# Where the second operand of a multiply is read, in an attention-and-FFN kernel: PSUM or an SBUF copy

**Trace summary.** One profiled execution on the slowest core, in us unless ns is written; L12 is line 12 of the kernel. 1 busy time (PEld: TensorE's weight loads), 2 busy tenths in 40 slices (PEclk: granted clock), 3 DMA queues, 4 the chain that ended last, 5 costly groups with the idle time before them and its releaser, 6 DMA issues.

```text
span 218.6 us, 3702 instructions; the slowest of 8 cores (213.4 to 218.6 us)
## 1 busy us (share of the span) xinstructions
PE 169.0 (77%) x1426; PEld 124.3 (57%) x1426; DVE 179.1 (82%) x270; ACT 118.1 (54%) x180; POOL 115.0 (53%) x99
## 2 busy tenths in 40 slices
PE   0570968299697989992699988985996554999994
PEld 0220935057444544461589876874884544888884
DVE  0759469999999899998998796899998799997434
ACT  2141344764345591048867979329988470229750
POOL 0014492049793599944388878636662075256200
PEclk9997699959969999899589999999999585699999
DMA  5999977561570875009977999649602477001021
GB/s 115 273 271 313 292 240 181 177 253 36 174 270 3 189 292 193 0 6 322 324 279 241 315 303 302 260 155 363 259 0 64 196 218 298 0 9 45 27 73 50
DMA packets 9473, 40.34 MB, mean 185 GB/s; under 512 B 1394, under 2 KB 3826, under 8 KB 5744
## 3 DMA queue, kind: packets, MB, share of 16 engines
q1 hardware_dynamic: 9456, 40.11, 56.8%
HBM read 37.49 MB, written 1.05 MB: 176 GB/s over the span
## 4 chain that ended last, share of the span: by engine, by line
DVE 39%; PE 28%; DMA 16%; issue 6%; SPq 5%; ACT 3%; POOL 2%; DVEq 0%; ACTq 0%
PE work L1274 11%; DVE am L762 11%; DMA raw<-in_wgu 11%; PE work L1244 7%; DMA raw<-in_wgu_last 5%; PE slots L1129 4%; DVE ws L779 3%; DVE region L998 2%; DVE region L873 2%; DVE region L1044 2%; PE work L1177 2%; PE slots L1122 2%; DVE region L1050 1%; DVE region L845 1%; DVE M L840 1%
## 5 line engine op out<-in xcount | busy, mean ns | idle before, releaser
L762 DVE TENSOR_REDUCE am<-raw 128x2 f32<-128x2048 f32 (+2 forms) x28 | 67.1, 2396 | 11.0 <-DMA raw<-in_wgu 8.1
L501 POOL TENSOR_SCALAR raw<-raw,rw 128x1024 f32<-128x1024 f32 x43 | 47.7, 1122 | 35.5 <-DVE rw L785 35.5
L584 ACT ACTIVATE wT<-slots 128x1024 bf16<-128x1024 f16 x43 | 41.0, 1036 | 13.7 <-PE slots L1122 13.7
L1244 PE MATMUL work<-region,wT 128*128 128x256 bf16 (+1 forms) x352 | 40.8, 274 | 0.0
L1244 PEld LDWEIGHTS work<-region,wT 128*128 128x128 bf16 (+1 forms) x352 | 34.3, 99 | 4.0 <-issue 0.2
L1122 PE MATMUL slots<-ident,raw 128*128 128x128 f16 x344 | 24.9, 227 | 8.0 <-ACT ident L669 5.1
L1274 PE MATMUL work<-region 128*128 128x128 bf16 x352 | 26.6, 235 | 5.3 <-DVE region L1050 5.3
L1122 PEld LDWEIGHTS slots<-ident,raw 128*128 128x128 f16 x344 | 21.9, 102 | 14.3 <-DMA const<-in_const 5.9
L1274 PEld LDWEIGHTS work<-region 128*128 128x128 bf16 x352 | 22.9, 105 | 8.8 <-DVE region L1050 5.7
L584 ACT ACTIVATE region<-slots 128x1024 bf16<-128x1024 f16 (+1 forms) x26 | 23.0, 955 | 8.1 <-PE slots L1129 8.1
L622 ACT ACTIVATE region<-work 128x512 f32<-128x512 f32 x22 | 12.9, 596 | 21.2 <-PE work L1136 16.1
(11 more groups left out here) (113 smaller groups left out, 253.0 us busy)
## 6 DMA issues: line engine op xcount, KB each, us to landing
raw<-in_wgu SPq DMA_DIRECT2D x21, 1024.0 KB, 9.4
raw<-in_wd SPq DMA_DIRECT2D x6, 1376.0 KB, 7.8
region<-in_wd SPq DMA_DIRECT2D x2, 1376.0 KB, 10.1
region<-in_ctx SPq DMA_DIRECT2D x2, 512.0 KB, 11.1
xl<-in_x SPq DMA_DIRECT2D x4, 256.0 KB, 6.7
region<-region SPq DMA_DIRECT2D x4, 256.0 KB, 6.0
out<-xl SPq DMA_DIRECT2D x7, 128.0 KB, 1.8
region<-in_w_rms SPq DMA_DIRECT2D x1, 512.0 KB, 6.3
```

What stands on the lines that cost most here:

```text
L501: pool.tensor_scalar(raw_gu(u)[:, g, :], raw_gu(u)[:, g, :], rw[:, u, g:g + 1], LOW_MAGIC, ALU.mult, ALU.add).then_inc(rounded_by_pool, 1)
L584: act.activation(out_ap, src, ACT.Copy, bias=-HALF_MAGIC).then_inc(slot_free, 1)
L762: dve.tensor_reduce(am[:, u, 0:n], src, AX_X, ALU.max, apply_absolute_value=True).then_inc(row_max_done, 1)
L1244: mm = pe.matmul(bank[0:n, g * L:(g + 1) * L], w, qT[:, k, :], start=(k == 0), stop=(k == NK - 1))
```

**Timings so far.**

- time, median of 3 runs: 224.67 us
- the profiled execution's span, slowest core: 218.6 us (all cores 213.4 to 218.6)
- busy: PE / VectorE / ScalarE / GpSimd: 77% / 82% / 54% / 53%
- chain that ended last: VectorE / PE / DMA: 39% / 28% / 16%
- VectorE multiply of 128 x 1024 with one operand in PSUM (L820), mean: 1220 ns
- the same size with both in SBUF (L873), in the chain at 57.53 us: 1.22 us
- GpSimd's key products of h = 1 (L525, two of 128 x 1024): from 75.56 us, 5.64 us
- ScalarE's copy of "rb" (L734): from 176.04 us, 0.38 us
- granted clock of TensorE at 180 to 184, 184 to 187, 187 to 189.4, 189.4 to 194.7 us: 0.50, 0.50, 0.50, 0.96

**Task.**

```python
q, k = heads(layernorm(x)), heads(ctx)               # 8 heads of 128 columns
corr = ifft(fft(q) * conj(fft(k))).real              # over the 256 positions
w, idx = top_k(corr, 11); w = softmax(w)
attn = sum(w_i * take(ctx, min(idx_i + pos, L - 1)))
x = x + tanh(g_x) * attn
h0 = rmsnorm(layernorm(x)) * w_rms
q1, s = round(h0 / s), max|h0| / 127                 # one scale for each token
gate, up = q1 @ round(Wg/wsg).T * s * wsg, q1 @ round(Wu/wsu).T * s * wsu
h = silu(gate) * up                                  # 256 x 2752
q2, s2 = round(h / s2), max|h| / 127
x = x + tanh(g_f) * (q2 @ round(Wd/wsd).T * s2 * wsd)
```

**Patch.** For each half h, the last two of the four weight spectra are no longer copied to SBUF by ScalarE; VectorE's two multiplies in `weighted` read them in PSUM, and VectorE gives their banks free afterwards. For the down stage the inverse token scales are not copied either; VectorE reads them in PSUM. GpSimd no longer multiplies a part of `hid`: VectorE scales all 22 row blocks of both token tiles, where it had scaled 13 of the first and 10 of the second, and the bounds of the parts move.

```diff
-SPLIT_ROWS = [13, 10]
-ROUNDED = [(0, 0, 4), (0, 4, 8), (0, 8, SPLIT_ROWS[0]), (0, SPLIT_ROWS[0], NI),
-           (1, 0, SPLIT_ROWS[1]), (1, SPLIT_ROWS[1], NI)]
+ROUNDED = [(0, 0, 4), (0, 4, 8), (0, 8, 14), (0, 14, NI), (1, 0, 11), (1, 11, NI)]
...
 # GpSimd, key_products and held_products
-                    pool.tensor_tensor(KS[h][:, k], KS[h][:, k], WS[h][:, 0], ALU.mult).then_inc(key_prod_done, 1)
+                    pool.tensor_tensor(KS[h][:, k], KS[h][:, k], WS[h], ALU.mult).then_inc(key_prod_done, 1)
...
 # GpSimd, down stage
-            wait_emptied(pool, "rb")
-            for t in range(NT):
-                c = slice(t * P, (t + 1) * P)
-                rest = hid[:, SPLIT_ROWS[t]:NI, c]
-                pool.tensor_tensor(rest, rest, rb[:, c].unsqueeze(1).broadcast_to([P, NI - SPLIT_ROWS[t], P]),
-                                   ALU.mult).then_inc(scaled_by_pool, 1)
...
 # ScalarE
-                    for i in range(4):
-                        empty(WS[h][:, i // 2, i % 2, :], "wf", h, i)
+                    for i in range(2):
+                        empty(WS[h][:, i, :], "wf", h, i)
...
-            act.activation(rb, full(act, "rb")[:, 0:L], ACT.Copy).then_inc(freed("rb"), 1)
...
 # VectorE, weighted
-                for i in range(4):
-                    wait_emptied(dve, "wf", h, i)
                 dve.wait_ge(u_swapped[h], 64)
+                for i in (2, 3):
+                    full(dve, "wf", h, i)
+                b = work_use("wf", h, 2)[0]
+                spectrum = work[:, b:b + 2, :]
                 for k in range(2):
-                    dve.tensor_tensor(S1[h][:, k], US[h][:, k], WS[h][:, 1], ALU.mult).then_inc(weighted_done, 1)
+                    dve.tensor_tensor(S1[h][:, k], US[h][:, k], spectrum, ALU.mult).then_inc(weighted_done, 1)
+                dve.wait_ge(weighted_done, 2 * (h + 1))
+                for i in (2, 3):
+                    dve.sem_inc(freed("wf", h, i), 1)
...
 # VectorE, down stage
-            wait_emptied(dve, "rb")
-            scaled = 0
-            for t, g0, g1 in ROUNDED:
+            scales = full(dve, "rb")[:, 0:L]
+            for n, (t, g0, g1) in enumerate(ROUNDED):
                 c = slice(t * P, (t + 1) * P)
-                if g0 < SPLIT_ROWS[t]:
-                    mine = hid[:, g0:g1, c]
-                    dve.tensor_tensor(mine, mine, rb[:, c].unsqueeze(1).broadcast_to([P, g1 - g0, P]),
-                                      ALU.mult).then_inc(scaled_by_vector, 1)
-                    scaled += 1
-                    dve.wait_ge(scaled_by_vector, scaled)
-                else:
-                    dve.wait_ge(scaled_by_pool, t + 1)
-                dve.tensor_scalar(q2[:, g0:g1, c], hid[:, g0:g1, c], MAGIC, -MAGIC, ALU.add, ALU.add).then_inc(hidden_rounded, 1)
+                part_of = hid[:, g0:g1, c]
+                dve.tensor_tensor(part_of, part_of, scales[:, c].unsqueeze(1).broadcast_to([P, g1 - g0, P]),
+                                  ALU.mult).then_inc(hidden_scaled, 1)
+                dve.wait_ge(hidden_scaled, n + 1)
+                if n == len(ROUNDED) - 1:
+                    dve.sem_inc(freed("rb"), 1)
+                dve.tensor_scalar(q2[:, g0:g1, c], part_of, MAGIC, -MAGIC, ALU.add, ALU.add).then_inc(hidden_rounded, 1)
```

More of the change, by code:

```diff
@@ L236, in program @@
         US = [quarters(part(2 * D)) for _ in range(2)]
-        PT, S1_0, WS_0 = (quarters(part(2 * D)) for _ in range(3))
+        PT, S1_0 = (quarters(part(2 * D)) for _ in range(2))
         folds = part(2 * D)
         qf, kf = halves(folds[:, 0:D]), halves(folds[:, D:2 * D])
-        S1, WS = [S1_0, PT], [WS_0, quarters(folds)]
+        S1, WS = [S1_0, PT], [halves(part(D)), halves(folds[:, 0:D])]
         qn = halves(part(D))
@@ L262, in program @@
         gs = [part(2 * L).rearrange("p (i l) -> p i l", i=2) for _ in range(2)]
-        mx, sbc, rb = part(L), part(L), part(L)
+        mx, sbc = part(L), part(L)
         dg = part(L).rearrange("p (t k) -> p t k", t=NT)
@@ L353, in program @@
         hidden_diag_done = sem("hidden_diag_done")
-        scaled_by_pool = sem("scaled_by_pool")
-        scaled_by_vector = sem("scaled_by_vector")
+        hidden_scaled = sem("hidden_scaled")
         hidden_rounded = sem("hidden_rounded")
@@ L531, in held_products @@
                     pool.wait_ge(weighted_done, 2 * h + k + 1)
-                    pool.tensor_tensor(US[h][:, k], US[h][:, k], WS[h][:, 0], ALU.mult).then_inc(held_prod_done, 1)
+                    pool.tensor_tensor(US[h][:, k], US[h][:, k], WS[h], ALU.mult).then_inc(held_prod_done, 1)
             pool.memset(minus_half[:, :], -0.5).then_inc(set_up, 1)
```

**Outcome.** New time over old: 0.9557, so faster.

The changed kernel takes 215.99 us, the median of 7 runs (212.74 to 221.42), against 225.3 us for the kernel before in the same session (7 runs, 221.9 to 226.98). The ratio is 0.9557, 95% interval 0.9468 to 0.9646. The medians count every run; the ratio leaves out those in which one die ran at a lower clock.

What follows compares the result with a forecast made beforehand. The down stage's end was taken as set by VectorE's scaling and rounding, then TensorE, with VectorE and GpSimd blocking each other. Sum: 224.7 - 5.3 (down stage) - 0.7 (attention) = 218.7 us, range 216.4 to 222.0.

Steps and rivals of the forecast that it cites:

- the attention term: Attention's two multiplies by weight spectra end 3.6 us earlier; TensorE gains some 1.2 us, of which 0.7 us is counted.
- That only part of TensorE's 1.2 us would be kept: After attention, loads released by TensorE's transposes come earlier by as much; 0.7 us counted, range allowing it kept whole or lost.
- The down-stage term: Down stage: TensorE, fed every 1.2 us, has 33 matmuls (2.3 us) left after VectorE and resumes transposes 5.3 us earlier.
- VectorE's term: Down stage: 6.6 us scaling 5632 columns, 3.6 us rounding, 0.4 us semaphores; VectorE done near 186.9 us instead of 189.4.
- mostly at full clock: Down stage: TensorE, fed every 1.2 us, stays mostly at full clock; half clock throughout would gain 2 us less.
- That VectorE and GpSimd shut each other out: Down stage: both block each other from SBUF (512 columns 3.90 us, 1280 only 1.48 without GpSimd); expected to go.
- The slower way: Multiplies reading a PSUM broadcast take twice as long; VectorE done near 193.5 us, kernel about 228 us; slower kernel chance 0.04.

**Why the prediction was wrong.**

The main cause of the outcome is that VectorE and GpSimd no longer hold each other up, in two places: a multiply of 512 columns in the down stage went from 3.90 to 0.68 us, and two of 1024 in attention from 5.34 to 2.35. In the down stage, where GpSimd no longer multiplies, the median core fell from 17.8 to 13.2 us between the matmul that spreads the token scales and the next transposes. In attention, where VectorE's two multiplies read a spectrum in PSUM beside GpSimd, it fell from 86.0 to 83.3 us between the first row maximum and the rounding of the tokens. With only the attention multiplies changed the kernel took 220.24 us against 224.89, with only the down stage changed 220.14; with both it took 215.99 against 225.3. By these medians the two are worth about the same, by the stretches 4.5 and 2.7 us; the runs don't settle the shares more closely.

**The forecast** was 218.7 us, with a range of 216.4 to 222.0. The time fell 0.4 us below the range.

**The step that failed** is the attention term. The prediction said that TensorE, busy with transposes until then, gains only some 1.2 us from the shorter multiplies, and counted 0.7 us. It measured TensorE's idle time (1.16 us) although VectorE was the engine on which attention ran late. Before the change VectorE went without a wait from the multiplies at 76.95 us through the next residual at 82.21, the row maxima of three weight units and the residual after that at 93.56, so what it saved counted. The two multiplies went from 5.34 to 2.35 us and started about 0.8 us earlier; 1.93 us of this was lost in a wait for TensorE's aggregate, and some 1.8 us stayed (from the residual ahead of the multiplies to the one behind them, the median core took 13.1 us before and 11.35 after). The rest of the gain, 0.9 us, lies ahead of that and behind it, and was not traced to a cause. The stretch gained 2.7 us in the profiled run, and 3.0 with only the attention multiplies changed. With 2.7 in place of 0.7 the same sum is 224.7 - 5.3 - 2.7 = 216.7 us, inside the range and 0.7 from the measured time. Part of that closeness is luck: with the 4.5 us that the median core gained in the down stage, instead of 5.3, it is 217.5 us.

**That only part of TensorE's 1.2 us would be kept** through the weight loads can't be judged. From the rounding of the tokens to the matmul of the scales, the median core took 72.5 us before and 73.1 after. But it also took 73.8 with only the down stage changed, which changes nothing there, so 0.6 us is within what the stretch varies by.

**The down-stage term held.** Forecast were 10.6 us of VectorE, 33 matmuls of 2.3 us behind it, and 5.3 us gained. Measured were 10.7 us, 33 matmuls in 2.54 us, and 5.4 us gained against the slowest core, from which the forecast was read (18.7 us before), but 4.5 us on the median core (17.8 before). With only the down stage changed the kernel took 4.75 us less. Within VectorE's term the sizes were a little off: the rows give 6.5 us of multiplies and 3.4 of rounding, the forecast wrote 6.6 and 3.6, and 6.7 and 4.0 were measured. TensorE's clock was at 0.95 in the stretch, 0.66 before, as "mostly at full clock" had it, although it was fed every 1.0 to 2.6 us and not every 1.2. Also as forecast, TensorE ran almost without a gap from there on, in the same 21.9 us to VectorE's last instruction.

**That VectorE and GpSimd shut each other out** held, and can be made sharper. With GpSimd working and the scales in PSUM, VectorE's multiply took 0.67 us instead of 3.90, but the rounding still took 2.15 and 2.93 us instead of 0.43. With GpSimd away and the scales in SBUF, the multiply took 0.69 us. So the PSUM operand did the work in attention, where GpSimd stays: there the multiplies took 2.35 us even when they started as late as before. In the down stage the PSUM operand alone, with GpSimd still multiplying its share, gave 1.0 of 4.5 us; the other 3.5 came with GpSimd's leaving and the new bounds of the parts, which no run separates. The Trainium skill, "SBUF — State Buffer", section "Who interferes with whom", says that a VectorE instruction with two SBUF inputs contends with a GpSimd instruction that reads SBUF, that VectorE's two-port modes contend with GpSimd as well, and that the later one blocks for the whole of the other's instruction. These runs agree: 5.34 against 2.35 us for the first, and roundings that end 0.3 us behind GpSimd's instruction for the third. For the second, the rounding took 2.15 to 2.93 us instead of 0.43 beside GpSimd; that it runs in a two-port mode is only suggested by its pace, 0.83 us for 1280 columns where the multiply takes 1.48.

**The slower way**, multiplies that take twice as long when they read a broadcast in PSUM, didn't come: 512 columns took 0.68 to 0.69 us from either place.

**What stays open.** The two profiled executions differ by 8.1 us on the slowest core but by only 5.7 us on the median core. Over the runs that the ratios count, the span of the median core was 216.1 to 222.3 us before (6 runs) and 209.8 to 210.5 after (3 runs), 9.0 us between the means. The profiled execution of before, at 215.5 us, was a quick one. The mean granted clock of all cores went from 0.877 to 0.932 over these runs, and was 0.910 in the profiled execution of before. Where the other runs of before spent their extra 3 to 4 us isn't seen, as only one was traced; the lower clock is a likely reason and was not tested. So of the 3.3 us by which the gain (9.3 us by the medians) passed the forecast 6.0, the attention term explains 2.0, and the rest stays open.

**What to carry to other kernels.**

Before giving GpSimd a share of an elementwise stage, look at how long VectorE's instructions take beside it: here GpSimd had 21 of the 44 row blocks, and VectorE finished its other 23, and the rounding, 2.2 us later than it finishes everything alone. Where GpSimd has to work at the same time, leave one operand of VectorE's two-operand instructions in PSUM, and remember that an instruction with one operand can be blocked all the same: the rounding from SBUF to SBUF was (2.15 to 2.93 us instead of 0.43), the row maxima of a weight unit were not (2.27 us beside GpSimd's multiplies and without them). And judge what a shorter wait is worth on the engine whose list runs late, not on the one that shows the idle time; compare stretches within a core, since start times differ by 2 us between cores.

**What the runs showed of the hardware.**

- An operand in PSUM made VectorE's multiply no slower: 1.22 us for 128 x 1024 from either place, and 0.68 to 0.69 us for 128 x 512 with a broadcast operand.
- GpSimd pays too: its two products of 128 x 1024 took 5.64 us beside VectorE's SBUF multiplies and 4.68 us beside those that read PSUM.
- A tiny instruction is blocked too: VectorE's scale of a weight unit on 128 x 2 took 0.17 us in the kernel before with GpSimd idle (at 106.82 us), and 0.83 us at 86.01, until GpSimd's multiply ended at 86.82.
- TensorE got more out of the down stage than VectorE: counted from the matmul of the scales, on the median core, the rounding ended 2.7 us sooner (10.7 against 13.4) and the next transposes began 4.5 us sooner. Its standing still only in gaps of 0.4 to 0.7 us went with a granted clock of 0.95, the gaps of over 2 us before with 0.66. Cores of one execution differ in this: before, a clock of 0.63 until VectorE was done went with 18.7 to 18.8 us of scaling, 0.69 to 0.72 with 17.5 to 17.8.
